# Reordered issues in the scan stage of a two-layer Mamba, retention and mixture-of-experts kernel

## The diff under test

Five things are reordered or held back; no arithmetic changes. ScalarE copies the next unit's relu ahead of the first half of its u. GpSimd makes the inflow of state 1 one step sooner, right behind that of state 0. In every unit the last C rows are loaded between the diagonal stores of the second and the third pair. In the first unit B's rows are loaded ahead of the diagonal stores, and the first pair's block is loaded before the other pairs' diagonals are stored. The zero blocks are stored only once x and the second set of weights have arrived.

```diff
--- before.py
+++ after.py
@@ -665,13 +665,13 @@
                             silu(m)
                         if m >= 2 and n == 9:
                             collect(m - 2)
-                        if m + 1 < UNITS and n == 11:
-                            keep_pre(m + 1, 0)
                         if m < UNITS:
                             if n in (8, 9, 10):
                                 square(m, n - 8)
                             if n == 11:
                                 relu_again(m)
+                        if m + 1 < UNITS and n == 11:
+                            keep_pre(m + 1, 0)
 
                     def collect(m):
 
@@ -1024,8 +1024,9 @@
                     inflow(1)
                     for s in range(STEPS):
                         m, n = s // NS, s % NS
-                        if s + 3 < STEPS and (s + 3) % NS in BY_G and s + 3 > 1:
-                            inflow(s + 3)
+                        for ahead in (3, 4):
+                            if s + ahead < STEPS and (s + ahead) % NS in BY_G and s + ahead > 1 and ((s + ahead) % NS == 1) == (ahead == 4):
+                                inflow(s + ahead)
                         times_c(s)
                         if n == 12 and m + 1 < UNITS:
                             dt_times_u(m + 1)
@@ -1072,6 +1073,8 @@
                     def zero_blocks():
 
                         sy.wait_ge(s_eps, 1)
+                        sy.wait_ge(s_x[3], 16)
+                        sy.wait_ge(s_w[1], 48)
                         for r in range(len(PAIRS)):
                             sy.dma_start(blocks[r, 0:P * 8 * HQ].rearrange("(p f) -> p f", p=P),
                                          dg[0][:, :, :, :].rearrange("p n k q -> p (n k q)")).then_inc(s_dout, 16)
@@ -1094,10 +1097,14 @@
 
                     def diagonals_in(k):
 
-                        r = k % len(PAIRS)
                         sy.wait_ge(s_dout, 16 * len(PAIRS) * (1 + 4 * (k // len(PAIRS) + 1)))
                         if k >= DGS:
                             sy.wait_ge(s_pin, 2 * (k - DGS) + 2)
+                        load_block(k)
+
+                    def load_block(k):
+
+                        r = k % len(PAIRS)
                         sy.dma_start(dg[k % DGS][:, :, :, :].rearrange("p n k q -> p (n k q)"),
                                      blocks[r, 0:P * 8 * HQ].rearrange("(p f) -> p f", p=P)).then_inc(s_dg[k % DGS], 16)
 
@@ -1109,16 +1116,19 @@
 
                     zero_blocks()
                     rows_out(0)
-                    for i in range(len(PAIRS)):
-                        diagonals_out(i)
                     b_in(0, 0)
+                    diagonals_out(0)
                     c_in(0)
-                    diagonals_in(0)
+                    sy.wait_ge(s_dout, 16 * (len(PAIRS) + 4))
+                    load_block(0)
                     for m in range(UNITS):
                         if m >= 1:
                             rows, first, end = PADS[m - 1]
                             sy.dma_start(rows[first:end, :], a["pads"][first:end, :]).then_inc(s_pads, 16)
                         c_in(4 * m + 1)
+                        if m == 0:
+                            for i in range(1, len(PAIRS)):
+                                diagonals_out(i)
                         if len(BY_G) > BG:
                             b_in(m, 1)
                         if m == 0:
@@ -1130,10 +1140,12 @@
                         if m + 1 < UNITS:
                             rows_out(m + 1)
                             b_in(m + 1, 0)
-                            for i in range(len(PAIRS)):
+                            for i in range(2):
                                 diagonals_out((m + 1) * len(PAIRS) + i)
                         c_in(4 * m + 3)
                         if m + 1 < UNITS:
+                            for i in range(2, len(PAIRS)):
+                                diagonals_out((m + 1) * len(PAIRS) + i)
                             unit_diagonals_in(m + 1, 0, 9)
                             c_in(4 * m + 4)
                             unit_diagonals_in(m + 1, 9, 13)
```

## What the kernel has to compute

```python
u = silu(sum((u_pad[:, k:k + L, :] * conv_w[:, k] for k in range(4))) + conv_b)
dbc = u @ xproj_w.T
dt = softplus(dbc[..., :dt_rank] @ dt_w.T + dt_b)
Bm = dbc[..., dt_rank:dt_rank + 16]
Cm = dbc[..., dt_rank + 16:]
dA = exp(dt[..., None] * -exp(A_log))
dBu = (dt * u)[..., None] * Bm[:, :, None, :]
def step(h, inp):
    dA_t, dBu_t, C_t = inp
    h = dA_t * h + dBu_t
    return (h, einsum('bdn,bn->bd', h, C_t))
y = ys + u * D          # ys: the steps' second results
out = y * silu(z) @ out_w.T
```

## Where the time went without the edit

| | before |
|---|---|
| time, median of 3 runs | 1464.19 us (1459.6 to 1464.72) |
| time of the profiled execution | 1458.52 us |
| its span | 1456.7 us |
| TensorE matmuls busy | 1301.8 us (89%) |
| VectorE busy | 1125.4 us (77%) |
| GpSimd busy | 1013.4 us (70%) |
| ScalarE busy | 944.8 us (65%) |
| mean granted TensorE clock | 0.974 |
| chain that ended last | TensorE 62%, VectorE 15%, ScalarE 8% |

### Profiler output for the unedited kernel

The page is one execution under the profiler, slowest core; times in us unless marked ns, Lnnn a source line. Parts: engine busy times, 40 slices in busy tenths (PEclk is TensorE's granted clock), DMA queues, the critical chain, the costliest instruction groups (busy, mean ns, idle before and its releaser), DMA issues.

```text
span 1456.7 us, 27228 instructions
## 1 busy us (share of the span) xinstructions
PE 1301.8 (89%) x9694; PEld 970.3 (67%) x9694; DVE 1125.4 (77%) x1846; ACT 944.8 (65%) x1714; POOL 1013.4 (70%) x620
## 2 busy tenths in 40 slices
PE   6699999999999999999998878889998999996595
PEld 2366767667666766666676664569996666666593
DVE  6699999999999899899999965233337888875376
ACT  6778877887787788779778753125545555442243
POOL 2688989898898889889989943403334565573542
PEclk9899999999999999999999999999999999998897
DMA  5434344444434443443434214302216000020223
GB/s 158 152 120 135 107 135 137 129 140 135 130 92 139 132 139 131 134 137 89 154 118 153 99 65 193 105 2 83 83 40 206 2 2 1 9 65 25 80 70 98
DMA packets 133156, 150.17 MB, mean 103 GB/s; under 512 B 78944, under 2 KB 104032, under 8 KB 123312
## 3 DMA queue, kind: packets, MB, share of 16 engines
q1 hardware_dynamic: 128256, 138.63, 30.2%
q0 software_dynamic: 4768, 9.81, 2.1%
HBM read 134.40 MB, written 19.87 MB: 106 GB/s over the span
## 4 chain that ended last, share of the span: by engine, by line
PE 62%; DVE 15%; ACT 8%; issue 6%; POOL 3%; DMA 2%; another core or an unknown queue 2%; SPq 1%; DVEq 0%; POOLq 0%; ACTq 0%
PE py L516 9%; PE pa L495 8%; PE pq L402 5%; DVE hh L875 4%; DVE hh L865 3%; PE pb L471 3%; PE bank L1523 2%; PE bank L1533 2%; PE pr L1977 2%; PE bank L1519 2%; PE py L512 2%; PE pr L1991 2%; PE pq L444 2%; PE pr L2180 2%
## 5 line engine op out<-in xcount | busy, mean ns | idle before, releaser
L1013 POOL TENSOR_TENSOR hc<-hh,cs 128x1024 f32<-128x1024 f32 x256 | 598.2, 2372 | 72.3 <-DVE hh L865 60.3
L516 PE MATMUL py<-ident,hc 128*128 128x128 f32 x2048 | 271.4, 276 | 21.6 <-ACT yt L713 19.4
L516 PEld LDWEIGHTS py<-ident,hc 128*128 128x128 f32 x2048 | 231.9, 142 | 74.8 <-issue 32.4
L875 DVE TENSOR_TENSOR_SCAN hh<-pa,st,hh 128x512 f32<-128x512 f32 x192 | 233.1, 1266 | 22.1 <-POOL hh L1003 18.7
L865 DVE TENSOR_TENSOR_SCAN hh<-da,st,pa 128x512 f32<-128x512 f32 x192 | 234.3, 1262 | 8.2 <-ACT da L695 3.6
L495 PEld LDWEIGHTS pa<-dg,dtut 64*128 64x128 f32 x2048 | 129.3, 192 | 105.5 <-issue 103.0
L495 PE MATMUL pa<-dg,dtut 64*128 64x128 f32 x2048 | 153.1, 290 | 37.6 <-DVE yz L884 12.7
L700 ACT ACTIVATE pa<-dt,w 128x512 f32<-128x512 f32 x256 | 167.0, 681 | 25.9 <-DVE hh L875 15.6
L695 ACT ACTIVATE da<-dt,w 128x512 f32<-128x512 f32 x256 | 168.9, 711 | 0.0
L402 PE MATMUL pq<-xn,w 128*128 128x512 f32 x248 | 122.5, 619 | 3.6 <-ACT xn L729 3.6
L1003 POOL TENSOR_TENSOR hh<-dtu,bs 128x1024 f32<-128x1024 f32 x48 | 113.5, 2364 | 8.9 <-DMA bs<-bcrows 7.8
(11 more groups left out here) (340 smaller groups left out, 2672.5 us busy)
## 6 DMA issues: line engine op xcount, KB each, us to landing
cs<-bcrows SPq DMA_DIRECT2D x64, 1024.0 KB, 4.8
dg<-blocks SPq DMA_DIRECT2D x64, 256.0 KB, 4.1
bs<-bcrows SPq DMA_DIRECT2D x48, 256.0 KB, 3.7
xsorted<-in_pads SPq DMA_DIRECT2D x13, 387.0 KB, 3.7
blocks<-bcrows SPq DMA_DIRECT2D x256, 1.0 KB, 2.6
rot<-in_rot SPq DMA_DIRECT2D x4, 1024.0 KB, 5.0
wx<-in_l_w SPq DMA_DIRECT2D x4, 1024.0 KB, 11.3
ysort<-ytoken SPq DMA_DIRECT2D x14, 256.0 KB
```

What stands on the lines that cost most here:

```text
L516: i = pe.matmul(py[:, h * CH + kt * P:h * CH + (kt + 1) * P], hc[s % HCS][:, h, t], ident[:, :], is_transpose=True, start=n == 0 and kt == ...
L875: v.tensor_tensor_scan(hh[s % HHS][:, h, :], pa[i % SLOTS][:, :], hh[s % HHS][:, h, :], 0.0 if first else st[:, m % 2, n, h:h + 1], ALU.mu ...
L1013: g.tensor_tensor(hc[s % HCS][:, :, :], hh[s % HHS][:, :, :], cs[j % 2][:, s % CG, :].unsqueeze(1).broadcast_to([P, HF, CH]), ALU.mult).th ...
```

## Expected

The prediction took one transfer, B's rows, to bound the start and an almost full TensorE, through its waits, the later units. It summed 7.0 + 0.5 + 6 + 0.5 = 14 us, so 1464 - 14 = 1450 us, range 1441 to 1459.

## Timing with the edit

New time over old: 0.9861, so faster.

| | before | after |
|---|---|---|
| median of 10 runs | 1461.18 us (1454.07 to 1464.81) | 1442.62 us (1433.15 to 1447.29) |
| ratio, 95% interval | | 0.9861 (0.9835 to 0.9887) |
| profiled execution, its span | 1458.52 us, 1456.7 us | 1441.78 us, 1440.0 us |
| first and last copy of y on ScalarE | 111.5 and 862.0 us | 102.3 and 842.8 us |
| from the last copy of y to the end | 594.7 us | 597.1 us |

The kernel became 1.4% faster, about 20 us by the ratio. Between the two profiled executions 9.2 us are gained up to the first copy of y (the end of the first unit's sum), 10.0 us in the units behind it, and 2.4 us are lost in the rest of the model, which the change doesn't touch and which took from 588.2 to 600.8 us in the profiled executions of this study.

What follows compares the result with a forecast made beforehand.

Steps and rivals of the forecast that it cites:

- The start: Scan stage's start: B's rows queued ahead of sixteen diagonal stores move GpSimd's first inflow and every scan behind it 7.0 us sooner.
- holding the zero blocks back: First unit: storing the zero blocks later may let x land a little sooner, counted as 0.5 us.
- The relu copy: Later units: copying relu before u's half starts VectorE's last softplus step sooner, saving 6 of TensorE's 9.5 us of waits.
- The step that failed: Later units: VectorE's 23.9 us behind GpSimd's second inflow and GpSimd's 8.3 us for C rows shrink, together worth 0.5 us.
- neither engine sets the pace: Later units: VectorE and GpSimd don't set the pace; TensorE's 19.4 us behind ScalarE's copy of y absorb what VectorE gains.
- The second inflow: Later units: VectorE's 23.9 us of waits for it shrink but are absorbed; 0.5 us counted together with the C rows.
- The way to the other side: Each new unit: late diagonals of the last two pairs hold TensorE 1.5 us, 22 us in 15 units, about 1472 us; slower 0.04.

## Review

### Why the prediction was right in direction and too small in size

The kernel became faster by 1.4% (ratio 0.9861), 20 us. The forecast was 14 us, a ratio of 0.9904. The main cause of the outcome is transfers that stood behind many small stores in the one queue: the first unit's B rows (7.0 us) and every unit's last C rows (7.3 us when moved alone, about 10 us when taken out of the whole change). Each is about half a per cent by itself, with an interval that leaves 1 out. Together they multiply to 0.9952 x 0.9950 = 0.9902, about 14 of the 20 us. The other 6 us belong to the relu copy and the second inflow; these runs don't resolve how they are shared. All four ratios multiply to 0.9865, against 0.9861 for the whole.

| kernel | C rows moved | last minus first copy of y | GpSimd waits for C rows | profiled execution (median) | ratio |
|---|---|---|---|---|---|
| before | no | 750.5 us | 8.3 us | 1458.5 us (1459.8 to 1464.6) | 1 |
| first unit's loads alone | no | 753.5 us | 10.7 us | 1457.2 us (1456.7) | 0.9952 |
| relu copy alone | no | 754.2 us | 16.6 us | 1469.8 us (1463.5) | 0.9984 |
| inflows back to back alone | no | 758.0 us | 33.3 us | 1469.3 us (1461.4) | 0.9978 |
| whole change less the C rows | no | 755.4 us | 34.0 us | 1456.5 us (1453.4) | 0.9929 |
| C rows alone | yes | 747.0 us | 0 | 1450.7 us (1451.8) | 0.9950 |
| whole change less the relu copy | yes | 746.9 us | 0 | 1444.9 us (1445.1) | 0.9867 |
| whole change | yes | 740.5 us | 0 | 1441.8 us (1442.6) | 0.9861 |

Stage and wait are from the profiled execution alone. Before has three medians, one for each session.

Point by point:

- The start. The prediction said that B's rows, queued ahead of sixteen diagonal stores, let GpSimd's first inflow start 7.0 us sooner, and gave 0.5 us more for holding the zero blocks back. Right: the inflow went from 44.7 to 36.9 us, and the first unit's loads alone made the kernel 7.0 us faster. Of the 7.8 us, 0.9 are VectorE's, whose dt times u was ready at 36.8 us instead of 37.7. The holding back of the zero blocks was not tried alone.
- The relu copy. It said that TensorE waits 9.5 us for the softplus step in the later units and that 6 of them are saved. The wait fell from 9.5 to 3.5 us. On top of the other parts it took the stage from 746.9 to 740.5 us. Alone it gave a ratio of 0.9984 (0.9949 to 1.0018) and no shorter stage, in an execution 6.4 us above its median in which GpSimd waited 16.6 us for C rows. That fits a saving which shows only where the C rows come in time, but doesn't show it: each stage is one execution, and neither timed pair (0.9984 alone, 0.9861 against 0.9867 in the whole) can tell 6 us from none.
- The step that failed, and made the sum too small. The prediction gave 0.5 us to the C rows and the second inflow together, because "neither engine sets the pace" and GpSimd's waits for C rows were only 8.3 us. The C rows alone are worth 7.3 us. In the profiled execution of before the reason holds: from 100 to 870 us no transfer is on the chain that ended last. In others it doesn't. The execution of before, at 1458.52 us, was one of the quicker ones; with the old order of the C rows the wait was 10.7, 16.6, 33.3 and 34.0 us in four other executions. GpSimd is busy for 91% of the stage before (685.7 of 750.5 us), so its slack is about 4 us a unit. In the execution with 34.0 us, the whole change with the C rows put back, the diagonal stores and the loads of C rows take 6.3% and 3.4% of the chain between 100 and 870 us. In one of its units, of 52.4 us, GpSimd idled 4.51 us for C rows, then VectorE idled 3.90 us for GpSimd's inflow, then TensorE 2.21 us for VectorE's scan.
- Why the C rows are late in some units is open. The time of the sixteen stores is only a part of it: they took 12.01 us in the longest unit of the inflows alone, which took 53.2 us, but 10.29 us in the one of 52.4 us, as against 10.27 us in a unit of before in which GpSimd waited 0.21 us. In the unit of 52.4 us GpSimd's product started 7.30 us after the C load was issued, in the one of 53.2 us 5.80 us after it. Nor is the wait shown to be chance alone: both executions above 30 us have the two inflows back to back, and none of the three up to 16.6 us has. The old order may cost more with the inflows moved, which would fit the 10 us inside the whole change against 7.3 us alone; no run tells the two apart.
- The second inflow. Small in these runs: alone 0.9978 (0.9944 to 1.0013), and with the C rows moved the stage is 746.9 us with it and 747.0 without it. Here the argument held that VectorE's waits for GpSimd are absorbed: the 15.0 us of them that are left with the C rows alone go, and the stage stays. TensorE's wait for the copy of y, which was to absorb them, is 24.5 us with the inflow moved and 23.9 without.
- The way to the other side, late diagonals of the last two pairs, did not come about: the eight stores now behind the C load ended at 725.0 us in a unit whose first two blocks were loaded at 728.0, and among the waits after the change, from 60 to 890 us, TensorE has none for a block.

```profile
714.10 5.10 SPq L1094 DMA_DIRECT2D blocks<-bcrows  x8
719.25 0.60 SPq L1061 DMA_DIRECT2D cs<-bcrows  x1
719.95 5.06 SPq L1094 DMA_DIRECT2D blocks<-bcrows  x8
728.04 0.81 SPq L1108 DMA_DIRECT2D dg<-blocks  x2
730.46 0.32 SPq L1061 DMA_DIRECT2D cs<-bcrows  x1
735.74 0.32 SPq L1108 DMA_DIRECT2D dg<-blocks  x1
736.10 0.53 SPq L1127 DMA_DIRECT2D xsorted<-in_pads  x1
```

In these lines of the transfer queue after the change, the C rows are issued 5.15 us behind the start of the stores, not 12.05 us as in the unit of 53.2 us. The Trainium skill says in "DMA: Bandwidth & Descriptors", section "Anatomy of one DMA", which is on transfers that GpSimd issues, that the DMA engines never wait for a semaphore and the issuing sequencer does so before it dispatches a transfer. By that, whatever stands behind a waiting transfer in the queue starts late too, and the trace agrees for this queue: the load of pads in the last line has no wait of its own in the program, and it was issued only at 736.10 us, right behind a block load that the queue held until 735.74.

### What to carry to other kernels

Where one queue issues all transfers, read its own timeline beside the waits: a large load that an almost full engine needs belongs ahead of small stores whose results are needed later. A wait of 8 us in one profile is a sample; if the order leaves no margin, look at its longest single value and at a second execution before it is given nothing, and look where the profiled execution stands among the timed ones. Changes of this kind can be too small to resolve one by one, so they are timed together as well; that one of them pays only with another is to be tested, not assumed.

### What the runs showed of the hardware

Stores of single elements (1 KB in each) took 0.63 us of the queue apiece (5.06 us for eight), and sixteen of them in a row took between 10.3 and 12.1 us with no change in what they store. With the C rows put back into the whole change, the twelve runs fall into two groups about 11 us apart; no trace shows what decides between them.

The start differs between executions with the granted clock. In the whole change's profiled execution the granted clock is 1.00 from 20 to 40 us; with the first unit's loads alone, it is 0.83, part of that time at the lower of the two levels, though the two programs are the same up to there. The stretches, with the granted clock third from the end (columns: stretch, length, busy times and instructions of TensorE's matmuls and weight loads, VectorE, ScalarE and GpSimd, granted clock, DMA share, GB/s), and then the four matmuls that give the first B and C rows. After:

```profile
20.00:30.00 10.00, 8.52 (x25) 3.68 (x25) 9.52 (x40) 8.12 (x11) 4.65 (x5) 1.00 0.33 108
30.00:40.00 10.00, 7.25 (x26) 3.63 (x24) 4.37 (x4) 9.02 (x13) 8.91 (x10) 1.00 0.77 242
```

```profile
22.44 1.88 PE L418 MATMUL pq<-uz,w 128*128 128x512 f32 x4
```

Of the first unit's loads alone:

```profile
20.00:30.00 10.00, 8.18 (x18) 3.23 (x17) 9.13 (x42) 6.12 (x9) 3.73 (x4) 0.83 0.27 98
30.00:40.00 10.00, 8.04 (x25) 4.48 (x24) 5.08 (x5) 9.78 (x13) 7.27 (x10) 0.83 0.73 252
```

```profile
23.47 3.28 PE L418 MATMUL pq<-uz,w 128*128 128x512 f32 x4
```

The first inflow came at 36.9 us in the one and at 39.1 in the other, and the first copy of y at 102.3 and 106.6. Of the eight profiled executions three had 1.00 from 20 to 40 us, before, the whole change and the whole change less the C rows, and they are the ones to compare with each other: the first copy of y came at 111.5, 102.3 and 103.4 us. The others had 0.83 from 20 to 30 us: there it came at 112.2 to 113.6 us with the old start and at 106.3 and 106.6 with the new one. So the start is worth 8 to 9 us in the one group and 6 to 7 in the other, one execution each, and the timed runs of its first unit's loads alone say 7.0.
